# Issuing the down product of a gated feed-forward layer one unit earlier, and a bias split one phase later

**Profile.** One profiled execution on the slowest core, in us unless ns is written; L12 is line 12 of the kernel. 1 busy time (PEld: TensorE's weight loads), 2 busy tenths in 40 slices (PEclk: granted clock), 3 DMA queues, 4 the chain that ended last, 5 costly groups with the idle time before them and its releaser, 6 DMA issues.

```text
span 1361.9 us, 28055 instructions
## 1 busy us (share of the span) xinstructions
PE 1147.4 (84%) x9480; PEld 686.6 (50%) x9480; DVE 1028.0 (75%) x2493; ACT 698.0 (51%) x1208; POOL 676.4 (50%) x821
## 2 busy tenths in 40 slices
PE   1179986888999998429995889999999999999998
PEld 1157763565666564327774335454554545545443
DVE  6755655787888885545554988988988988888885
ACT  3233441545555554114333547767666576666665
POOL 5750421653333333472061885656656556665664
PEclk9999995898999997559997999999999999999999
DMA  8232220000000000033011543433443334443454
GB/s 251 93 114 62 86 70 1 25 9 2 2 0 0 0 1 1 4 90 117 28 54 38 141 117 113 120 102 105 122 116 113 109 109 119 112 116 112 133 135 107
DMA packets 90739, 107.15 MB, mean 79 GB/s; under 512 B 13806, under 2 KB 54512, under 8 KB 89980
## 3 DMA queue, kind: packets, MB, share of 16 engines
q1 hardware_dynamic: 85944, 93.51, 23.7%
q0 software_dynamic: 4096, 8.40, 2.3%
q10 hardware_dynamic: 580, 3.68, 0.9%
HBM read 88.76 MB, written 16.78 MB: 77 GB/s over the span
## 4 chain that ended last, share of the span: by engine, by line
PE 49%; DVE 19%; issue 18%; POOL 9%; ACT 4%; DMA 1%; POOLq 0%; SPq 0%; DVEq 0%; ACTq 0%
PE PS L1081 5%; PE PS L1083 5%; PE PS L1082 5%; POOL R L1659 4%; PE PS L591 3%; PE PS L579 3%; DVE R L1220 2%; PE PS L1104 2%; PE PS L1106 2%; PE PS L1105 2%; PE PS L575 2%; PE PS L581 2%; PE PS L593 2%; PE PS L580 2%; DVE PS L1208 2%
## 5 line engine op out<-in xcount | busy, mean ns | idle before, releaser
L1161 POOL TENSOR_TENSOR R<-R 128x512 f16<-128x512 f32 x256 | 297.1, 1161 | 209.4 <-ACT R L1146 208.8
L1146 ACT ACTIVATE R<-R 128x512 f16<-128x512 f32 x256 | 160.6, 627 | 152.3 <-DVE R L1220 151.4
L1208 DVE SCALAR_TENSOR_TENSOR PS<-PS,R 128x512 f32<-128x512 f32 x256 | 177.3, 693 | 70.9 <-PE PS L1083 48.8
L1220 DVE TENSOR_TENSOR R<-PS,R 128x512 f32<-128x512 f32 x256 | 174.4, 681 | 7.7 <-POOL R L1161 4.6
L1140 ACT ACTIVATE R<-PS 128x512 f32<-128x512 f32 x256 | 150.4, 588 | 55.5 <-PE PS L1083 53.8
L1474 ACT ACTIVATE R<-PS 128x768 f32<-128x768 f32 x128 | 103.5, 809 | 56.2 <-PE PS L1357 54.4
L492 POOL DMA_INDIRECT R<-sorted_y,pos x64 | 63.5, 992 | 128.1 <-DMA sorted_y<-R 113.9
L646 ACT ACTIVATE R<-PS 128x512 f32<-128x512 f32 x96 | 57.3, 597 | 133.7 <-PE PS L581 122.6
L1656 POOL TENSOR_TENSOR carrier<-minus_half 128x1 f32<-128x1 f32 x128 | 25.5, 199 | 195.7 <-ACT R L1474 195.4
L1081 PE MATMUL PS<-XH,wu_hi 128*128 128x512 f16 x256 | 98.0, 383 | 21.1 <-DVE R L1220 20.7
L687 DVE CAST R<-R 128x512 f16<-128x512 f32 x96 | 43.1, 449 | 95.5 <-PE PS L593 88.0
(11 more groups left out here) (290 smaller groups left out, 3178.0 us busy)
## 6 DMA issues: line engine op xcount, KB each, us to landing
R<-routed SPq DMA_DIRECT2D x512, 128.0 KB, 3.1
R<-sorted_x SPq DMA_DIRECT2D x12, 512.0 KB, 5.5
sorted_y<-R SPq DMA_DIRECT2D x24, 256.0 KB, 2.3
R<-in_w SPq DMA_DIRECT2D x2, 2048.0 KB, 8.5
sorted_x<-zeros SPq DMA_DIRECT2D x12, 256.0 KB, 4.5
X<-in_x SPq DMA_DIRECT2D x4, 512.0 KB, 4.8
out<-X SPq DMA_DIRECT2D x8, 256.0 KB, 3.2
sorted_x<-R,pos POOLq DMA_INDIRECT x64, 2.2
```

The costliest lines, as they stand in the source:

```text
L1146: act.activation(h_hi[:, (u - 1) % H_BUF, :], t2[:, (u - 1) % 2, :], ACT.Copy).then_inc(S("f1_hi"), 1)
L1161: g.tensor_tensor(h_lo[:, u % H_BUF, :], t2[:, u % 2, :], h_hi[:, u % H_BUF, :], ALU.subtract).then_inc(S("f1_lo"), 1)
L1208: v.scalar_tensor_tensor(PS[:, 2 + b, :], PS[:, 2 + b, :], INV_A, gate[:, u % G_BUF, :], ALU.mult, ALU.mult)\
L1220: v.tensor_tensor(t2[:, b, :], PS[:, 2 + b, :], w_rows[:, u % W_BUF, :], ALU.mult).then_inc(S("f1_t2"), 1)
```

**Timings so far.**

| | before |
|---|---|
| median of 3 runs | 1363.98 us |
| profiled execution, its own time | 1363.66 us |
| its span, first to last instruction | 1361.9 us |
| TensorE (PE) busy | 1147.4 us, 84% |
| VectorE (DVE) busy | 1028.0 us, 75% |
| ScalarE (ACT) busy | 698.0 us, 51% |
| GpSimd (POOL) busy | 676.4 us, 50% |
| mean granted TensorE clock | 0.942 |
| 900 to 1300 us: PE, DVE, ACT, POOL busy in each 100 us | 96.4 to 97.6, 85.7 to 88.4, 64.6 to 67.8, 57.5 to 63.3 us |

**Computes.**

```
x = x + 0.5 * ffn0(layernorm(x))      # 8 experts, one per token, 128 -> 512 -> 128, gelu
x = x + attention(layernorm(x))       # 16 heads of 8
x = x + 0.5 * ffn0(layernorm(x))
x = x + 0.5 * ffn1(layernorm(x))      # below
x = x + linear_attention(layernorm(x))
x = x + 0.5 * ffn1(layernorm(x))

def ffn1(x):                          # 4096 tokens of 128; 32 experts of width 64, 8 "zero" experts
    w = top-6 of softmax(x @ classifier.T) * 2.5
    out = x * (sum of w over the zero experts)
    for e in range(32):
        gate, up = split(x @ Wgu[e].T)
        out = out + w[e] * ((silu(gate) * up) @ Wd[e].T)
    return out
```

**Modification.** The down product of unit u - 1, not of unit u - 2, is issued in iteration u, between the gate and the up product of unit u + 2. The copy, the transposes and the addition at the end of a pass come one iteration earlier, and the loops are one iteration shorter at the end. Apart from that, the splits of the biases b2 and b1 go from phase 1 (behind w1) to phase 2 (ahead of w2); the order of all splits among themselves stays as it was.

```diff
-        SPLIT_PHASES = [["wr"], ["w1", "b2", "b1"], ["w2"], ["wv", "bv2", "cw"], ["bqk2", "wqk"], ["wd"], ["wg"], ["wu"]]
+        SPLIT_PHASES = [["wr"], ["w1"], ["b2", "b1", "w2"], ["wv", "bv2", "cw"], ["bqk2", "wqk"], ["wd"], ["wg"], ["wu"]]
...
-        TAIL = 6
+        TAIL = 5
...
 def f1_pe(pe):
...
             for u in range(FIRST_UNIT, UNITS + TAIL):
                 if 0 <= u + 2 < UNITS:
                     gates(u + 2)
-                if 2 <= u <= UNITS + 1:
-                    down(u - 2)
+                if 1 <= u <= UNITS:
+                    down(u - 1)
                 if 0 <= u + 2 < UNITS:
                     ups(u + 2)
-                if u > U1 and u % U1 == 3:
+                if u > U1 and u % U1 == 2:
                     by_token(u // U1 - 1)
...
 def f1_act(act):
...
-                if u > U1 and u % U1 == 3:
+                if u > U1 and u % U1 == 2:
                     act.wait_ge(S("f1_down"), u // U1 * U1)
                     act.activation(yT, PS[:, ACC, :], ACT.Copy).then_inc(S("f1_yT"), 1)
...
 def f1_dve(v):
...
-                if u > U1 and u % U1 == 5:
+                if u > U1 and u % U1 == 4:
                     add(u // U1 - 1)
```

**After the run.** Run time went up by 0.86%.

The kernel after takes 1375.54 us (median of 4 runs, 1374.03 to 1376.91), beside 1363.82 us (4 runs) for the kernel before on the same chip: 11.7 us slower, ratio 1.0086, 95% interval 1.0067 to 1.0103.

A forecast was written before the change was run, and what follows sets the result against it. TensorE was taken to bound the last feed-forward stage, at 1.94 us a unit. 1364 us plus 6 for late low halves plus 0.65 for one more down product, the start net zero, gave about 1370 us, range 1361 to 1381.

The forecast's parts named there:

- The margin: Last feed-forward stage: down product issued one period earlier, so its slack behind GpSimd's low half falls from 2.88 to 0.94 us.
- What the lost margin costs: Last feed-forward stage: low half late instead of the second product, some 15 passes losing 0.3 to 0.5 us each, 6 us.
- One more down product ahead of the last up product: End of the last feed-forward stage: the last up product has one more down product ahead of it, costing 0.65 us.
- the crowding of VectorE: Last feed-forward stage: the addition to X moves into the unit with VectorE's 1.14 us reciprocal; no separate size summed.
- The start: Bias split at 35.30: up to 3.76 us moves forward, but it then delays w2's split; net zero, give or take 1 us.
- The other side: Low halves always in time, accumulator free a unit earlier, 3.8 us gained at the start kept: 1360 us; faster given 0.17.

**Why the prediction was right in its result, with a cause left out.**

- **The result.** 1370 us was forecast (1361 to 1381) and slower as the likeliest; 1375.5 us was measured. The direction and the range held; the loss was 11.7 us where 6.65 us were summed.
- **The margin: right.** The forecast said that TensorE issues each down product one period of 1.94 us sooner and that the margin behind GpSimd's low half shrinks from 2.88 to 0.94 us. Over all 256 units its median went from 3.00 to 0.94 us. (At the unit that the forecast read it was 3.32 and 1.37 us; it had left out four transposes, 0.44 us, that stand ahead of this unit's down product.) TensorE's stops ahead of the down product, each counted once, went from 1.2 to 28.5 us.
- **What the lost margin costs: about right in size.** The forecast put 6 us on some 15 passes and said that the low half, and no longer VectorE's second product, would be what is late. So it came: TensorE stopped 27.6 us for the second product before and 8.5 us after, and 19.1 of the 27.3 us of new stops stand in the place of these. Outside the stretch from the first product of a pass's unit 4 to that of its unit 7 (units counted from 0; units 5 to 7 for short), the stage lost 6.8 us. With the low half multiplied last, which gives it 0.43 us more, 2.3 us of these were left; with the down product behind the up product as well, 0.7 us. So 4.5 to 6 us of the loss go with the early down product, 0.65 us of the larger figure not as a wait but as work (next point). The stage as a whole gained less from the two edits, 3.9 and 2.7 us, as units 5 to 7 lost more in these kernels (4.8 and 7.6 us instead of 4.2).
- **One more down product ahead of the last up product: seen.** The forecast added 0.65 us for it. The stage does hold three down matmuls more, 0.22 us each; no run took them away alone.
- **The step that failed: the crowding of VectorE, which got no price of its own.** The forecast named the addition that moves into the unit with the 1.14 us reciprocal, but summed nothing for it, and it had nothing of VectorE instructions that stand while GpSimd runs. Units 5 to 7 lost 4.2 us, 2.1 of them in the second pass. The reciprocal kept its 1.14 us; it was two small products of the routing behind it (L860, L817), with both inputs in SBUF, that grew. In the second pass, where GpSimd still works off additions of the first feed-forward layer without a gap, L860 went from 1.63 to 3.64 us and the next unit fell back by 2.6 us; with those GpSimd additions eight units later the row was 0.31 us long and that loss was gone, of which some 1.7 us came back where the additions then stood. In the other passes L817's median went from 518 to 1075 ns; with the addition alone put back into unit 5 it returned to 518 ns and the stage got 2.5 us shorter (the kernel's time, 1374.1 us, is not clear of the scatter around 1375.5 us).
- **The start: right.** The bias split moved behind the second half's routing was forecast at net zero. GpSimd's wait of 3.76 us fell to 0.47 us, but the split for which TensorE waits began at 69.42 instead of 69.66 us; the split moved alone took 1363.82 us, ratio 1.0002.
- **The other side: did not happen.** The 1360 us needed low halves always in time (TensorE stopped for them 57 times) and a gain at the start that is kept (it was not).

The main cause of the measured 11.7 us: the change moves work between engines that were nearly in step, and TensorE stood longer, 37.0 us ahead of the down and up products instead of 28.8 us. The larger part is the early down product. Of the stage's 11.0 us, 6.8 us lie outside units 5 to 7 of the passes, and all but 0.7 us of them were gone in the kernel whose down product stands behind the up product with its low half last. The other 4.2 us lie in units 5 to 7, where the addition now stands in unit 4 and VectorE's rows are held up beside GpSimd; how much of the 2.1 us outside the second pass is these rows and how much plain crowding was not separated. With all three edits at once (the addition put back, the GpSimd additions later, the down product behind the up product with its low half last) the kernel ran at 1.0018 of the time before, down from 1.0086. What the remaining 3.8 us of the stage are is open. ScalarE's copy, early in its queue, waits 12.1 us for the last down product in that kernel, but what it delays in unit 3 of a pass is made up in unit 4, so it is hardly the answer; no run took this wait alone away. It was not tried what the later GpSimd additions do to the kernel before, in which L860 stands 1.63 us too; so part of the recovery may be a gain that the kernel before could have as well.

**What to carry to other kernels.**

A margin that is cut shows as a new wait, but the new wait is not the loss: count a stop once, where the profile shows it at the weight load and again at its matmul, and subtract the stops that it displaces. Then price it by giving the margin back, and look place by place, not only at the total: here an edit took away 6 us at one place and added 3.4 us at another. When work moves in a VectorE queue beside a busy GpSimd, look for instructions with both inputs in SBUF whose largest duration is far above their smallest; where GpSimd has a backlog, such an instruction can stand for several of GpSimd's. A step at the end of a pass is only early if its input is early too: moved alone, it holds up all behind it in an in-order queue (32.7 us of ScalarE's waits in the kernel with only the end of the pass moved, which took 1375.4 us).

**What the runs showed of the hardware.**

A VectorE instruction that had to wait for GpSimd did not come in at the next change of instruction: of 0.31 us length, it stood 3.64 us beside five GpSimd instructions in a row, 4.23 us in the kernel with the addition put back and 4.83 us in the one with only the end of the pass moved, each time until GpSimd had nothing more to run. The Trainium skill, SBUF — State Buffer, section "SBUF: two separate sides", has the shared pair of ports held for the whole of the instruction that starts first and the other fully blocked; these rows show a wait that outlasts several such instructions. In the kernel before it came in after 1.63 us, between two of them; why there, no run tells.

In the kernel after, TensorE's clock fell after the stop that this made:

```profile
804.77 0.39 PE L1081 MATMUL PS<-XH,wu_hi 128*128 128x512 f16 x1 [2.15 <-DVE R L1220]
```

Matmuls right behind it took 0.64 instead of 0.38 us, the lower of the two clock levels (1.2 GHz), for some 3 us. The windows after (length; PE, PEld, DVE, ACT, POOL busy; clock, DMA share, GB/s):

```profile
803.00:809.00 6.00, 4.23 (x12) 1.52 (x13) 6.00 (x18) 2.23 (x4) 1.74 (x3) 0.72 0.12 45
809.00:815.00 6.00, 5.25 (x23) 1.63 (x20) 6.00 (x34) 2.23 (x4) 2.66 (x3) 1.00 0.27 95
```

The same stretch before has:

```profile
803.00:809.00 6.00, 3.88 (x18) 1.40 (x16) 6.00 (x26) 2.23 (x4) 3.63 (x4) 1.00 0.26 81
```

The stop alone does not settle it. With the addition put back into unit 5, the same matmul waited just as long and the clock stayed at its full level:

```profile
807.35 0.39 PE L1081 MATMUL PS<-XH,wu_hi 128*128 128x512 f16 x1 [2.15 <-DVE R L1220]
...
806.00:812.00 6.00, 3.76 (x15) 1.22 (x15) 6.00 (x20) 2.23 (x4) 2.06 (x2) 1.00 0.21 56
```

Why the clock fell in one and not in the other, no run tells. Units 5 to 7 of the second pass lost 2.1 us in both kernels, and VectorE is busy for all of the 6 us in each window, so the slower matmuls cost little here.
